# Token transposes ahead of the up products, and cast copies moved behind the third normalisation

### What is the reference?

```python
x = x + 0.5 * ffn(layernorm(x), router, gate_w, up_w, down_w, shared_*)
x = x + attention(layernorm(x), wq, wk, wv, wo)
x = x + 0.5 * ffn(layernorm(x), router, gate_w, up_w, down_w, shared_*)

def ffn(h):              # 32 experts, H = 1024, I = 512, each token goes to 4 of them
    idx, w = route(h)    # sigmoid scores, best 2 of 4 groups, top 4, weights normalised, x 2.5
    mixed  = sum_k w[k] * (silu(h @ gate[idx[k]].T) * (h @ up[idx[k]].T)) @ down[idx[k]].T
    shared = (silu(h @ shared_gate.T) * (h @ shared_up.T)) @ shared_down.T
    return mixed + shared
```

### What does the change do?

The transposes of slot k + 1 move from behind the up product of slot k to in front of it, and VectorE's copy of them moves in front of the product of gate and up. Of the 32 cast copies, 17 stood at the start, 8 behind the loads of the second feed-forward's shared weights, and 7 behind the third normalisation; now it is 8, 8 and 16.

```diff
 # pe_sparse
             if k >= 1:
                 pe_sp_htr(te, inv, k - 1)
+            if k + 1 < NSCHED:
+                pe_sp_xtr(te, inv, k + 1)
             if k >= 2:
                 te.wait_ge(S["sp_mul"], J - 1)
             for kk in range(KC):
...
             i_.then_inc(S["sp_u"], 1)
-            if k + 1 < NSCHED:
-                pe_sp_xtr(te, inv, k + 1)
             if k >= 1:
                 pe_sp_down(te, inv, k - 1)
 # dve_sparse
             if k >= 1:
                 dve_sp_ht(v, inv, k - 1)
+            if k + 1 < NSCHED:
+                dve_sp_xt(v, inv, k + 1)
             v.wait_ge(S["sp_u"], J + 1)
...
                          in1=sG[:, 512 * q:512 * (q + 1)]).then_inc(S["sp_mul"], 1)
-            if k + 1 < NSCHED:
-                dve_sp_xt(v, inv, k + 1)
 # pool_sparse, after the first feed-forward
-            pool_convert(g, 17, 25)
+            pool_convert(g, 8, 16)
             g.wait_ge(S["ln_x"], 3 * TT - 2)
-            pool_convert(g, 25, NR)
+            pool_convert(g, 16, NR)
 # pool_program, ahead of the first feed-forward
-        pool_convert(g, 0, 17)
+        pool_convert(g, 0, 8)
```

### What did one profiled run look like?

How to read it: one execution, slowest core, us unless ns; L and a number is a source line. 1 busy time by engine, 2 the same in 40 slices (tenths; PEclk the granted TensorE clock), 3 DMA queues, 4 the chain that set the end, 5 groups by cost and what they waited for, 6 DMA issues and landing times.

```text
span 2554.4 us, 30523 instructions; the slowest of 8 cores (2472.6 to 2554.4 us)
## 1 busy us (share of the span) xinstructions
PE 1752.7 (69%) x9739; PEld 827.8 (32%) x9739; DVE 925.3 (36%) x1599; ACT 519.9 (20%) x846; POOL 809.5 (32%) x832
## 2 busy tenths in 40 slices
PE   2798774766878778761376698857778788888600
PEld 1343232333434333320222343323334344444300
DVE  4576221211212212218846677312112222222266
ACT  5100011211212122212324410012112122222100
POOL 3001142544545445430000001135445455555200
PEclk9999987988989899885577699979889899999855
DMA  6999989999798997888794601498997886978798
GB/s 199 148 107 116 167 174 191 197 190 173 161 200 167 198 185 152 178 187 277 231 154 105 153 1 29 106 205 210 217 219 184 190 183 155 233 188 215 192 306 301
DMA packets 129897, 456.30 MB, mean 179 GB/s; under 512 B 61376, under 2 KB 61504, under 8 KB 110802
## 3 DMA queue, kind: packets, MB, share of 16 engines
q0 software_dynamic: 103824, 362.07, 70.5%
q1 hardware_dynamic: 25922, 92.28, 10.6%
HBM read 1327.63 MB, written 150.99 MB: 579 GB/s over the span
## 4 chain that ended last, share of the span: by engine, by line
PE 39%; DMA 31%; DVE 15%; issue 8%; another core or an unknown queue 3%; POOL 2%; ACT 1%; DVEq 1%; POOLq 0%; ACTq 0%; SPq 0%
DMA wT<-wch,idxwi 22%; PE pa L343 10%; PE pa L352 9%; DVE x_sb L835 5%; DMA wT<-pout_d 4%; PE pb L289 4%; PE pb L304 4%; PE pb L327 4%; PE pa L272 3%; PE pa L262 3%; DVE xgT L800 2%; DMA xln<-xln_d,rowi 2%; DMA xfm<-wch,idxwi 2%; PE pb L313 1%
## 5 line engine op out<-in xcount | busy, mean ns | idle before, releaser
L343 PE MATMUL pa<-wT,xgT 128*128 128x512 bf16 x1152 | 321.7, 430 | 280.4 <-DMA wT<-wch,idxwi 209.4
L808 DVE COPY hfm<-pb 128x512 bf16<-128x512 bf16 x192 | 81.5, 424 | 865.5 <-PE pb L313 746.7
L327 PE MATMUL pb<-wT,hfm 128*128 128x512 bf16 x1152 | 275.0, 382 | 21.4 <-DMA wT<-wch,idxwi 17.8
L1021 POOL DMA_INDIRECT xln<-xln_d,rowi x96 | 98.6, 1027 | 589.1 <-PE pb L304 239.0
L352 PE MATMUL pa<-wT,xgT 128*128 128x512 bf16 x1152 | 278.0, 385 | 0.0
L343 PEld LDWEIGHTS pa<-wT,xgT 128*128 128x128 bf16 x1152 | 114.4, 106 | 473.2 <-issue 391.8
L948 ACT ACTIVATE sG<-pa 128x512 bf16<-128x512 f32 x192 | 114.7, 597 | 668.8 <-PE pa L343 586.1
L821 DVE TENSOR_TENSOR sG<-pa,sG 128x512 bf16<-128x512 f32 x192 | 132.7, 691 | 321.5 <-PE pa L352 260.2
L1035 POOL DMA_INDIRECT wT<-wch,idxwi x216 | 215.5, 998 | 75.9 <-issue 53.4
L835 DVE SCALAR_TENSOR_TENSOR x_sb<-wT,w4a,x_sb 128x1024 f32<-128x1024 f32 x128 | 164.4, 1284 | 86.1 <-DMA wT<-pout_d 75.5
L938 ACT COPY xfm<-pb 128x512 f32<-128x512 f32 x192 | 108.8, 587 | 318.9 <-PE pb L327 300.7
(11 more groups left out here) (187 smaller groups left out, 2048.6 us busy)
## 6 DMA issues: line engine op xcount, KB each, us to landing
wT<-pout_d SPq DMA_DIRECT2D x32, 2048.0 KB, 10.3
wcache<-wch POOLq DMA_DIRECT2D x32, 1024.0 KB
wT<-wsh POOLq DMA_DIRECT2D x4, 3072.0 KB, 36.1
x_sb<-x SPq DMA_DIRECT2D x4, 2048.0 KB, 20.4
xln_d<-xln SPq DMA_DIRECT2D x32, 256.0 KB, 2.6
y<-x_sb SPq DMA_DIRECT2D x16, 512.0 KB, 11.3
wT<-wch,idxwi POOLq DMA_INDIRECT x216
xln<-xln_d,rowi POOLq DMA_INDIRECT x96
```

The lines of the kernel that those rows point to most:

```text
L327: i_ = te.matmul(pD[h2][:, 0:512], hT[k % 2][:, 128 * c:128 * (c + 1)], wL[b][:, o:o + 512], start=(c == 0), stop=(c == IC - 1))
L343: i_ = te.matmul(pGU[k % 2][:, 0:512], xT[:, 128 * kk:128 * (kk + 1)], wL[b][:, 512 * kk:512 * (kk + 1)], start=(kk == 0), stop=(kk == KC ...
L1021: g.indirect_dma_start(out=xg[b], out_offset=None, in_=xln_d, in_offset=IndirectOffsetOnAxis(rowi[:, j:j + 1], 0), bounds_check=bound["tok ...
```

### What were the times without the change?

| | |
|---|---|
| measured, median of 3 runs | 2588.13 us (2566.16 to 2594.35) |
| the profiled execution: its time, its span | 2555.98 us, 2554.4 us |
| spans of the eight cores | 2472.6 to 2554.4 us |
| TensorE busy | 69% of the span |
| DMA queue of GpSimd (software) | 362.07 MB, 70.5% of the DMA engines' span |
| first expert stage, about | 291 to 1137 us |
| second expert stage, about | 1650 to 2411 us |
| DMA busy share, 400 to 600 us | 0.98 |
| DMA busy share, 130 to 250 us | 1.02 |
| DMA busy share, 1400 to 1500 us | 0.43 |
| DMA busy share, 1500 to 1550 us | 0.00 |

### What was expected?

The expert stages were taken as bound by weight waits at expert changes and by copied-token-tile waits between. From 2588 us, 45 (covered copy), 5 (earlier loads) and 5 (cast copies) gave 2533; predicted 2535 us, 2495 to 2578 in 8 of 10 cases.

### Did it help?

| | before | after |
|---|---|---|
| median of 3 runs | 2588.13 us (2566.16 to 2594.35) | 2536.83 us (2530.28 to 2540.01) |
| profiled execution | 2555.98 us | 2540.01 us |
| spans by core, 0 to 3 | 2489.8, 2479.4, 2472.6, 2513.4 | 2467.5, 2462.9, 2457.1, 2500.8 |
| spans by core, 4 to 7 | 2554.0, 2533.3, 2480.3, 2554.4 | 2537.6, 2519.8, 2463.4, 2538.5 |

What follows compares the result with a forecast made beforehand.

Steps and rivals of the forecast that it cites:

- The step that failed: Expert stages: transposes and copy ahead of the up product remove most of 89.4 us of gate product waits; 45 us gained.
- The term that was mis-sized: GpSimd's weight loads, sent behind a gather that waited for transposes, go out 1 to 2 us sooner: some 5 us gained.
- a saturated transfer gains nothing from an early start: Weight loads in the expert stages: where the transfer itself is saturated, sending each 1 to 2 us sooner brings nothing.
- The cast copies: In front of the first expert stage's first tiles, a shorter backlog of cast copies frees perhaps 5 us.
- the shared product sets that start anyway: Start of the first tiles: set by the shared product, so the shorter backlog frees only perhaps 5 us.
- the sixteen late copies cost nothing: Before the second expert stage: sixteen copies, moved to idle DMA, end about when its first tiles are requested, 1585.2 us.
- The feared way to lose: Up product behind a late gather loses 1.89 us at each of roughly 40 expert changes, near 2620 us; slower 0.06.
- three quarters of the span: Share of the span given to the two expert stages, about 291 to 1137 and 1650 to 2411 us.

### Why the time was met and the reason was not

**The main cause is the earlier weight load.** GpSimd issues the gather of token rows and, behind it, the next gate/up weights. The gather waits for transposes. With these moved ahead of the up product, the load on cores 0 to 3 leaves 0.77 us after that product, where it had left 2.5 us after it (medians); on cores 4 to 7, which set the time, it leaves 1.7 to 2.2 us after it, where it had been 2.7 to 3.6 us. Sending the load ahead of the gather in the old kernel, with nothing else changed, gave delays of 0.8 to 1.1 us on all cores and a ratio of 0.9876 (0.9808 to 0.9943), as the whole change did (0.9874, 0.9824 to 0.9923). Holding the gather until the up product had ended, with all else as changed, left 0.9963 (0.9915 to 1.0012). The moved cast copies are the second cause: alone they gave 0.9948 (0.9910 to 0.9986).

**The step that failed.** The forecast said that the gate product's waits for the copied token tile, 89.4 us, would go and that half of that would survive as 45 us. The waits did go, to 19.6 us, and were worth nothing measurable: with the transposes and the copy in their new place but the weight loads late again, cores 4 to 7, the only ones with more than 5 us of such waits, were 10.4 us shorter than before, against 12.4 us with the cast copies alone (the difference is known to ± 4.6 us). In that kernel core 7 still waited 41.3 us for the copy, the three others 2.9 to 12.8. Three things were misread.

First, the cause of the wait. The forecast read a step as too short: the product of gate and up, and then the copy, would not fit beside a down product of 1.89 us. They do fit. On core 0 the product started at 2065.05 us, the copy ended at 2066.34 and the next gate product started at 2066.81 without a wait. In the very step that the forecast read, on core 7, VectorE's product was over at 829.63 us and VectorE then sat idle until its copy started at 830.87. The 1.24 us before the copy made the wait of 1.05 us. VectorE in these two steps, core 7 and then core 0 (idle before an instruction at the end):

```profile
828.94 0.69 DVE L821 TENSOR_TENSOR sG<-pa,sG 128x512 bf16<-128x512 f32 x1 [1.37 <-PE pa L352]
830.87 0.69 DVE L800 COPY xgT<-pb 128x1024 bf16<-128x1024 bf16 x1 [1.24 <-PE pb L304]
```

```profile
2065.66 0.68 DVE L800 COPY xgT<-pb 128x1024 bf16<-128x1024 bf16 x1
```

Secondly, the 89.4 us belonged to the one core shown. On cores 0 to 3 the same line held 3.4 to 4.6 us, and on core 4, whose span of 2554.0 us was as long as the slowest core's 2554.4, it held 19.4; yet all eight cores became shorter by 12.6 to 22.3 us. Thirdly, on the core shown, 42.5 of the 69.8 us came back as waits for weights: a step that ends sooner reaches the next expert change sooner. That the time of the weight load, and not the copy, counts is shown by the two kernels above, of which one sent only the load earlier and the other, with the copy in its new place, sent it late again; why the weights take as long as they do was not tried.

**The term that was mis-sized.** Earlier loads were put at 5 us, on the ground that a saturated transfer gains nothing from an early start. With the transposes moved alone, the cores were 10.8 us (cores 0 to 3) and 20.7 us (4 to 7) shorter on average, and with the weights sent ahead of the gather in the old order 18.3 and 28.8 us. On cores 0 to 3 the gate product's waits for weights fell between the two profiled executions from 298.6 to 282.3 us on average, by 16.3, and the spans by 16.7. With the weights sent ahead alone the waits fell by 19.2 and the spans by 19.6, so there the weight waits account for the gain. The ground was not baseless: about 56 such waits on each of these cores, each 1.77 us shorter, would be some 99 us (an estimate), and a fifth of that came through.

**The cast copies.** Said was about 5 us, from a shorter backlog in front of the first tiles. Moved alone they gave 11.5 us on cores 0 to 3 and 12.4 us on cores 4 to 7. The forecast's reason, that the shared product sets that start anyway, held for the first slot: its gate product on core 0 started at 287.7 us before and 290.3 us with the copies moved. It did not hold for the third slot, whose wait for weights fell from 13.31 to 2.82 us there. On cores 0 to 3 this wait fell by 6.8 to 10.5 us, where the spans of the two executions fell by 6.7 to 15.7 us; where the rest comes from stays open. That the sixteen late copies cost nothing held: the DMA engines are idle again (share 0.04) before the second expert stage asks.

**The feared way to lose.** The up product standing behind a late gather was put at 1.89 us for each of some 40 expert changes. The transposes' waits for gathers were 2.5 us in all in the two expert stages of core 7, and 3.1 us on core 0, so the gathers had landed in nearly every step.

**The time was met by luck.** 2535 us stood against 2536.83 us measured, but a sum of 45 + 5 + 5 us met it where the runs show about 0 for the covered copy, 11 to 21 for earlier loads and 11 to 12 for the cast copies. Its base of 2588.13 us, a median of three runs, was high as well: 23 later runs of the kernel before had a median of 2565.34 us, and 55 us from that would be 2510 us. By the ratio the gain was 1.3% against the 2.0% forecast. The forecast also put the two expert stages at three quarters of the span; by their bounds (291 to 1137 and 1650 to 2411 us) they are 63%.

The Trainium skill, page "DMA: Bandwidth & Descriptors", section "Anatomy of one DMA — SWDGE (gpsimd) path", says that DMA engines do not wait on semaphores: any wait happens on the issuing sequencer before dispatch. The traces agree: in a step of core 0 before, GpSimd idled 0.92 us until the transposes were done, and the weight load, which did not depend on them, left behind the gather.

### What carries over to other kernels?

On an engine that issues several streams of DMA in one order, a wait of one stream delays those behind it; put the transfer that ends on the critical path ahead of any that must wait for something else. Before putting a wait down to the length of the work in front of it, add that work up: if it fits, look for idle time inside the step. Before counting a wait of the profiled core as a gain, look at the same line on the other cores, above all on another that ends as late. And where a wait for data follows a wait for a neighbouring engine, take the first away alone and see whether the second grows.

### What did the runs show that was not expected?

The handoff from TensorE to VectorE took a different time on different cores of the same kernel. On core 0 before, the up product ended at 2064.80 us and VectorE's product started 0.25 us later; on core 7 before, the up product ended at 2122.00 us (2120.11 + 1.89) and VectorE started 1.41 us later, at 2123.41. VectorE's row of core 0, and then TensorE's up product and VectorE's row of core 7, before:

```profile
2065.05 0.69 DVE L821 TENSOR_TENSOR sG<-pa,sG 128x512 bf16<-128x512 f32 x1 [1.37 <-PE pa L352]
```

```profile
2120.11 1.89 PE L352 MATMUL pa<-xfm,xgT 128*128 128x512 bf16 x8
2123.41 0.69 DVE L821 TENSOR_TENSOR sG<-pa,sG 128x512 bf16<-128x512 f32 x1 [2.54 <-PE pa L352]
```

Over the 192 steps of the kernel before, cores 0 to 3 were regular: in eight of ten steps the product started 0.24 to 0.25 us after the up product, and the copy 0.41 us after the transposes. On cores 4 to 7 the median of the product's start was 0.24 to 0.25 us too, but in one step of ten it was later than 0.7 to 1.7 us, and the copy's start later than 1.35 to 2.0 us. On core 7, 38 of the waits for the copy (40.5 us) follow a product that started more than 0.5 us after the up product, and 57 (46.8 us) one that was on time; in the latter the copy itself started 1.35 us after the transposes (median), and not 0.41.

So late handoffs made the waits for the copy on these cores, and with them the rows that the forecast was built on: over the whole run 19.4, 53.6, 30.7 and 89.4 us on cores 4 to 7, against 3.4 to 4.6 us on cores 0 to 3. They stayed on the same four cores in the kernel with the weight load ahead of the gather (24.8, 43.4, 30.7 and 54.3 us against 3.4 to 4.6). Why the handoffs of cores 4 to 7 come late was not tried.
